# One of two quaternion products' first terms made on TensorE, and the sums behind it regrouped

## The edit

`less_rolled` is the identity minus the identity rolled by 8 columns. One matmul of it with `prod_00` puts a0*b0 - a2*b2 into `ps_c[:, 0]`. In TensorE's slot that matmul stands after `spectrum` and before `t1` (for the first unit, after the first `qkv`). It waits for `prod_00`, for `tripled` of the unit before, and for `sparsed` of two units before. a1*b1 now goes to SBUF (`prod_11`); GpSimd adds it to a3*b3, and VectorE makes c0 with one subtraction (`c0_last`). GpSimd no longer multiplies a2*b2. In VectorE's slot `strike(2, 3)` and `keep` now stand ahead of `square_01`.

```diff
--- before.py
+++ after.py
@@ -156,6 +156,7 @@
         gain = const[:, C_GAIN:C_GAIN + S]
         group = const[:, C_GROUP:C_GROUP + G]
         neg_hartley = sb("neg_hartley", [P, E])
+        less_rolled = sb("less_rolled", [P, E])
         eps_tile = sb("eps_tile", [P, T])
         zeros = sb("zeros", [P, T])
         minus_half = sb("minus_half", [P, NT])
@@ -193,8 +194,9 @@
         turns = sb("turns", [P, 3, S])
         frac = sb("frac", [P, 3, S])
         prod_00 = sb("prod_00", [P, S])
-        square23 = sb("square23", [P, 2, S])
-        sum23 = sb("sum23", [P, S])
+        prod_11 = sb("prod_11", [P, S])
+        square_33 = sb("square_33", [P, S])
+        sum_13 = sb("sum_13", [P, S])
         prod_20 = sb("prod_20", [P, 2, S])
         prod_23 = sb("prod_23", [P, 2, S])
         cross_a = sb("cross_a", [P, 2, S])
@@ -255,7 +257,7 @@
             "ln1_raw ln1_stats ln1_eps ln1_rstd ln1_mr ln1_shift ln1_norm "
             "ln2_raw ln2_stats ln2_eps ln2_rstd ln2_mr ln2_shift ln2_norm "
             "diffed turned rounded fraced cosined wqkv_sb "
-            "placed p00_r p11_r sq23_raw sq23_r p20_r p23_r c1c_r crossa_r crossb_r crossed c23a_r c0a_r c1a_r c1b_r c23b_r "
+            "placed p00_r p11_r sq33_r sum13_r less_rolled_made c0_ps p20_r p23_r c1c_r crossa_r crossb_r crossed c23a_r c1a_r c1b_r c23b_r "
             "c0_made c1_made c23_made tripled spec_ps filter_sb attn_ps x_mid mlp_ps x_ready resulted"
         ).split()}
 
@@ -489,6 +491,19 @@
                                          stop=(k == len(pieces) - 1), skip_group_check=True)
                 return last
 
+            def c0_base(n, first_unit):
+
+                if first_unit != (n.k == 0):
+                    return
+                pe.wait_ge(s["p00_r"], n.through())
+                if n.k == 0:
+                    pe.wait_ge(s["less_rolled_made"], 1)
+                else:
+                    pe.wait_ge(s["tripled"], n.through(1))
+                if n.k >= 2:
+                    pe.wait_ge(s["sparsed"], n.through(2))
+                pe.matmul(ps_c[:, 0], less_rolled[:, :], prod_00[:, :], start=True, stop=True).then_inc(s["c0_ps"], 1)
+
             def projection(n):
                 pe.wait_ge(s["filter_sb"], n.through())
                 out_free("proj", n)
@@ -524,9 +539,11 @@
 
             def slot(at):
                 at(2, spectrum)
+                at(3, c0_base, False)
                 at(4, t1)
                 at(1, fc, 2)
                 at(4, qkv, 0)
+                at(3, c0_base, True)
                 at(4, qkv, 2)
                 at(4, qkv, 1)
                 at(1, sparse_t)
@@ -809,9 +826,9 @@
                 b = quat[:, n.par, :, 1]
                 dve.wait_ge(s["placed"], n.through())
                 dve.wait_ge(s["kd_sb"], n.through())
-                taken(n, "c0a_r", "c1b_r")
+                taken(n, "c0_ps", "c1b_r", "sum13_r")
                 tt(prod_00[:, :], ps_c[:, 2], b[:, 0], ALU.mult).then_inc(s["p00_r"], 1)
-                tt(ps_c[:, 1], ps_c[:, 1], b[:, 1], ALU.mult).then_inc(s["p11_r"], 1)
+                tt(prod_11[:, :], ps_c[:, 1], b[:, 1], ALU.mult).then_inc(s["p11_r"], 1)
 
             def c23_first(n):
 
@@ -821,19 +838,10 @@
                 dve.wait_ge(s[f"rolled{n.par}"], n.pairs(32, 32))
                 tt(ps_c[:, 2:4], ps_c[:, 2:4], b[:, 2:4], ALU.mult).then_inc(s["c23a_r"], 1)
 
-            def c0_first(n):
+            def c1_first(n):
 
                 dve.wait_ge(s["p11_r"], n.through())
-                dve.wait_ge(s["p00_r"], n.through())
-                taken(n, "tripled")
-                if not n.static or n.k >= 2:
-                    dve.wait_ge(s["sparsed"], n.through(2))
-                tt(ps_c[:, 0], prod_00[:, :], ps_c[:, 1], ALU.subtract).then_inc(s["c0a_r"], 1)
-
-            def c1_first(n):
-
-                dve.wait_ge(s["c0a_r"], n.through())
-                tt(ps_c[:, 1, 1:S], ps_c[:, 1, 1:S], prod_00[:, 1:S], ALU.add).then_inc(s["c1a_r"], 1)
+                tt(ps_c[:, 1, 1:S], prod_11[:, 1:S], prod_00[:, 1:S], ALU.add).then_inc(s["c1a_r"], 1)
 
             def c23_second(n):
 
@@ -846,11 +854,11 @@
                 dve.wait_ge(s["c1a_r"], n.through())
                 tt(ps_c[:, 1, 1:S], ps_c[:, 1, 1:S], prod_00[:, 0:S - 1], ALU.subtract).then_inc(s["c1b_r"], 1)
 
-            def c0_second(n):
-
-                dve.wait_ge(s["c0a_r"], n.through())
-                dve.wait_ge(s["sq23_r"], n.through())
-                tt(ps_c[:, 0], ps_c[:, 0], sum23[:, :], ALU.subtract).then_inc(s["c0_made"], 1)
+            def c0_last(n):
+
+                dve.wait_ge(s["c0_ps"], n.through())
+                dve.wait_ge(s["sum13_r"], n.through())
+                tt(ps_c[:, 0], ps_c[:, 0], sum_13[:, :], ALU.subtract).then_inc(s["c0_made"], 1)
 
             def c1_third(n):
 
@@ -967,18 +975,17 @@
                 at(0, finish)
                 at(3, strike, 0)
                 at(1, add_mlp)
-                at(3, c0_second)
+                at(3, c0_last)
                 at(1, stats_1)
                 at(3, triple_products)
                 at(2, strike, 2)
                 at(3, take_top, 1)
                 at(2, take_top, 3)
                 at(3, strike, 1)
+                at(2, strike, 3)
+                at(2, keep)
                 at(4, square_01)
-                at(2, strike, 3)
                 at(4, c23_first)
-                at(2, keep)
-                at(4, c0_first)
                 at(4, c1_first)
                 at(3, spectrum_gain)
                 at(4, c1_second)
@@ -1053,17 +1060,17 @@
                 ready(n)
                 tt(prod_20[:, 1], a[:, 3], b[:, 0], ALU.mult).then_inc(s["p20_r"], 1)
 
-            def square_23(n):
+            def square_3(n):
                 a, b = pair(n)
-                ready(n, "sq23_r")
-                tt(square23[:, 0], a[:, 2], b[:, 2], ALU.mult)
-                tt(square23[:, 1], a[:, 3], b[:, 3], ALU.mult).then_inc(s["sq23_raw"], 1)
-
-            def sum_23(n):
-                pool.wait_ge(s["sq23_raw"], n.through())
+                ready(n, "sum13_r")
+                tt(square_33[:, :], a[:, 3], b[:, 3], ALU.mult).then_inc(s["sq33_r"], 1)
+
+            def sum_with_11(n):
+                pool.wait_ge(s["sq33_r"], n.through())
+                pool.wait_ge(s["p11_r"], n.through())
                 if not n.static or n.k:
                     pool.wait_ge(s["c0_made"], n.through(1))
-                tt(sum23[:, :], square23[:, 0], square23[:, 1], ALU.add).then_inc(s["sq23_r"], 1)
+                tt(sum_13[:, :], square_33[:, :], prod_11[:, :], ALU.add).then_inc(s["sum13_r"], 1)
 
             def product_23(n):
                 a, b = pair(n)
@@ -1106,6 +1113,9 @@
                 if b:
                     inverse_std(1, b - 1, "ln1", b)
             inverse_std(1, B - 1, "ln1", B)
+            pool.wait_ge(s["const_in"], 16)
+            tt(less_rolled[:, HD:E], ident[:, HD:E], ident[:, 0:E - HD], ALU.subtract)
+            tt(less_rolled[:, 0:HD], ident[:, 0:HD], ident[:, E - HD:E], ALU.subtract).then_inc(s["less_rolled_made"], 1)
             def rest_of_start():
                 pool.wait_ge(s["bn_mv_r"], 1)
                 tt(bn_sc[:, 2:3], bn_mv[:, 1:2], eps_tile[0:2 * G, 0:1], ALU.add).then_inc(s["bn_eps_r"], 1)
@@ -1121,9 +1131,9 @@
                 at(3, cross_1b)
                 at(4, difference)
                 at(3, cross_terms)
-                at(3, square_23)
+                at(3, square_3)
                 at(2, rstd_2)
-                at(3, sum_23)
+                at(3, sum_with_11)
 
             run_slots(pool, slot, rest_of_start, (cross_1b,))
```

## What the kernel has to compute

```python
def _to_quaternion(x):
    p1 = jnp.diff(x, axis=1, prepend=x[:, :1])
    p2 = jnp.roll(x, 1, axis=2)
    p3 = jnp.cos(x)
    return jnp.stack([x, p1, p2, p3], axis=-1)

def _hamilton(a, b):
    ...
    return jnp.stack([a0 * b0 - a1 * b1 - a2 * b2 - a3 * b3,   # c0
                      ...], axis=-1)

q, k, v = jnp.split(qkv, 3, axis=-1)
qk = _hamilton(_to_quaternion(q), _to_quaternion(k))
qkv_p = _hamilton(qk, _to_quaternion(v))
```

## Baseline

| what | value |
|---|---|
| median of three runs | 446.76 us |
| profiled execution, its own time | 444.25 us |
| its span in the trace | 442.5 us |
| VectorE (DVE) busy in the span | 379.0 us, 86% |
| ScalarE (ACT) busy | 365.7 us, 83% |
| TensorE (PE) busy | 351.7 us, 79% |
| GpSimd (POOL) busy | 340.1 us, 77% |
| one steady slot, 219.30 to 243.00 us | 23.70 us long |
| busy in that slot | ACT 22.18, DVE 22.26, PE 20.67, POOL 20.54 us |
| TensorE clock granted in that slot | 1.00 |

### One profiled run, no edit

One profiled execution on the slowest core, in us unless ns is written; L12 is line 12 of the kernel. 1 busy time (PEld: TensorE's weight loads), 2 busy tenths in 40 slices (PEclk: granted clock), 3 DMA queues, 4 the chain that ended last, 5 costly groups with the idle time before them and its releaser, 6 DMA issues. The chain is left out here.

```text
span 442.5 us, 6156 instructions
## 1 busy us (share of the span) xinstructions
PE 351.7 (79%) x1436; PEld 194.8 (44%) x1436; DVE 379.0 (86%) x1067; ACT 365.7 (83%) x594; POOL 340.1 (77%) x369
## 2 busy tenths in 40 slices
PE   0665585897988888888979797988888888968865
PEld 0232132363544545363637263544545362727444
DVE  7935878689998999999899999998999999889742
ACT  1397878999898989899999999899989899973540
POOL 3839499689889897989898989889897979794010
PEclk9997988799999999999999999999999999998999
DMA  4265202020301103020203040201002040300001
GB/s 134 73 153 165 72 0 72 1 71 0 74 1 46 27 19 79 0 72 2 72 1 73 0 96 1 72 2 47 25 15 58 0 97 1 73 0 24 0 25 47
DMA packets 10853, 19.81 MB, mean 45 GB/s; under 512 B 1815, under 2 KB 7100, under 8 KB 10818
## 3 DMA queue, kind: packets, MB, share of 16 engines
q1 hardware_dynamic: 10818, 19.43, 17.4%
HBM read 4.74 MB, written 1.05 MB: 13 GB/s over the span
## 5 line engine op out<-in xcount | busy, mean ns | idle before, releaser
L455 PE MATMUL ps_rot<-h,w_fc 128*128 128x512 f32 x128 | 67.7, 632 | 25.2 <-ACT h L557 23.2
L488 PEld LDWEIGHTS ps_out<-w_mlp,hidden 128*128 128x128 f32 x512 | 59.7, 192 | 4.7 <-issue 4.3
L488 PE MATMUL ps_out<-w_mlp,hidden 128*128 128x128 f32 x512 | 59.7, 275 | 0.0
L437 PE MATMUL ps_rot<-h,w_qkv 128*128 128x512 f32 x96 | 54.5, 684 | 5.1 <-ACT h L557 4.6
L557 ACT ACTIVATE hidden<-ps_rot,par_all 128x512 f32<-128x512 f32 x64 | 43.3, 680 | 17.3 <-PE ps_rot L455 17.1
L444 PE MATMUL ps_rot<-h_diff,w_qkv 128*128 128x512 f32 x96 | 48.6, 612 | 6.0 <-ACT quat L557 4.7
L385 PE MATMUL ps_rot<-const,normed 128*128 128x128 f32 x128 | 21.1, 290 | 39.5 <-ACT normed L586 39.5
L586 ACT ACTIVATE normed<-x_stream,shift,rstd 128x128 f32<-128x128 f32 x112 | 45.9, 482 | 6.2 <-POOL shift L1017 6.2
L557 ACT ACTIVATE quat<-ps_rot,par_all 128x512 f32<-128x512 f32 x48 | 32.9, 687 | 16.5 <-PE ps_rot L437 16.5
L1048 POOL TENSOR_TENSOR prod<-quat 128x512 f32<-128x512 f32 x16 | 26.3, 1645 | 25.6 <-DMA quat<-quat 25.6
L476 PE MATMUL ps_spec<-triple,neg_hartley 128*128 128x512 f32 x96 | 45.2, 608 | 0.0
(11 more groups left out here) (134 smaller groups left out, 981.7 us busy)
## 6 DMA issues: line engine op xcount, KB each, us to landing
quat<-quat SPq DMA_DIRECT2D x16, 720.0 KB
x_in<-in_L_attn_x_dram SPq DMA_DIRECT2D x4, 256.0 KB, 4.0
w_fc<-in_L_attn_fc_w_dram SPq DMA_DIRECT2D x4, 256.0 KB, 6.8
x_stream<-x_norm SPq DMA_DIRECT2D x4, 256.0 KB, 5.0
out_dram<-result SPq DMA_DIRECT2D x4, 256.0 KB, 2.3
w_qkv_raw<-in_L_attn_attn_w_dram SPq DMA_DIRECT2D x1, 768.0 KB, 4.6
quat<-quat SPq DMA_DIRECT2D x16, 48.0 KB
const<-shape_constants_dram SPq DMA_DIRECT2D x1, 400.0 KB, 3.4
```

What stands on the lines that cost most here:

```text
L437: pe.matmul(bank(name, n), w_qkv[:, j], h1[:, :], start=True, stop=True).then_inc(s[name + "_ps"], 1)
L455: pe.matmul(bank(name, n), w_fc[:, k * P:(k + 1) * P], h2[:, :], start=True, stop=True).then_inc(s[name + "_ps"], 1)
L488: last = pe.matmul(ps_out[:, i * E:(i + 1) * E], lhs(k, i), w, start=False, stop=(k == len(pieces) - 1), skip_group_check=True)
```

## A guess before measuring

The prediction took a loop of TensorE and ScalarE to set the 23.7 us slot; the added matmul fits its gap and VectorE's saving gives nearly nothing, so 446.3 us, no measurable change, range 442 to 450.5 us.

## On the chip

About level: a run takes 0.45% more time than it did.

The changed kernel takes 446.44 us (median of 20 runs, 444.50 to 449.33); the kernel before, timed beside it, takes 444.74 us (median of 20, 443.12 to 447.27). The ratio is 1.0045 with a 95% interval of 1.0026 to 1.0064: slower by some 2 us, a small loss, but clear of the noise. The profiled execution took 444.50 us, the shortest of its 20, with a span of 442.7 us. So the trace is read for where time moves, and the timed runs for how much.

A forecast was written before the change was run, and what follows sets the result against it.

The forecast's parts named there:

- the slot is a loop of TensorE and ScalarE: In a steady slot of 23.7 us, TensorE idles 1.52 us until ScalarE's normalised tiles let its transposes start at 229.12 us.
- the matmul fits its gap: In TensorE's steady slot, the added float32 matmul takes some 0.9 us between 227.6 and 229.12 us, leaving 0.3 us.
- VectorE gains nothing in a slot: In VectorE's steady slot, one subtraction of 0.70 us goes; VectorE waits longer for TensorE, with nearly none of 11 us returned.
- only the fill and the drain of the pipeline can move, by less than 1 us either way: At the pipeline's start and end, time could move by less than 1 us either way, the slots' loop being unchanged.

## Afterwards

### Why the prediction was right about the slots and wrong about the ends

**Main cause.** The change costs time only while the pipeline fills. GpSimd builds the new matrix `less_rolled` ahead of the first difference that TensorE waits for, in 0.43 + 1.31 us, and of the matmuls added for the first two units (1.69 and 1.02 us) the second stands right ahead of transposes that are ready to go. The build alone, put into the kernel before, made it 0.70% slower. In the changed kernel, with the build moved later, the ratio to the kernel before fell from 1.0052 to 1.0005; with those two matmuls cut from 512 to 32 columns as well, to 0.9956. Each is worth some 2 us, uncertain by about 1.6 us, and against them stand 2.0 us that the rest of the change gives back; the traces show a gain of that size in the drain.

**Right: the slot is a loop of TensorE and ScalarE, and the matmul fits its gap.** Forecast was that ScalarE's normalised tiles release TensorE's transposes in each slot and that the added matmul fits into the 1.52 us in which TensorE idles ahead of them. In the steady slot that was read, its operand was forecast for 227.9 us and the end of its issue for 228.8 us. Shifted by the common lag of 2.41 us the operand was there at 227.77 us and the matmul began at 227.83 us. It took 1.13 us and not 0.9, so 0.17 us of the gap remained and not 0.3. The transposes kept their 229.12 us and the slot its 23.70 us.

**Right in the outcome, wrong in the way: VectorE gains nothing in a slot.** Forecast was that it would save 0.70 us and wait that much longer for TensorE. It saved nothing, because the first sum of c1, with both operands in SBUF, took 1.59 us in place of 0.70 while GpSimd was at work. That this costs nothing in time was shown by letting the sum read PSUM again: it took 0.69 us, VectorE's wait grew from 0.62 to 1.53 us, and the ratio stayed at 1.0053 against 1.0052 of the changed kernel.

**Wrong: "only the fill and the drain of the pipeline can move, by less than 1 us either way".** This is the step that failed. Both moved by more. The fill lost some 4 us in the timed runs (1.7 to 2.2 for the two matmuls, 2.1 to 2.6 for the build), and the drain gave back 1.79 us, from the last triple product but one to its filtered spectrum. The reckoning had put the matmul into a gap of the steady slots and had not asked whether the first units have it; before the change the transposes of the fill followed the spectrum passes with no wait at all. It had not costed the build of the matrix, a step off the slots but right ahead of one that TensorE waits for. And it had counted VectorE's saving for next to nothing in the drain too, where TensorE waited 1.05 us for VectorE before the change and not at all after it.

**The time against the range.** 446.44 us lay close to the 446.3 us forecast, but by luck: the kernel before was timed at 444.74 us beside it and not at the 446.76 us of its first three runs. Against that the change is a loss of 0.45%, where none was forecast.

**What stays open.** No trace shows how the delay of the build reaches the end. In the one profiled execution of the kernel before with only the build added, the difference matmuls came 2.16 us late, but the slots only 0.67 us, while its median is 3.2 us longer. It is also open how much of the fill's cost is the added work's own time and how much the slower clock around it. The six spectrum passes of the first unit took 4.61 us after the change and 4.18 us before, at granted clocks of 0.58 and 0.64 in these stretches, and the kernel with only the build added had a mean granted clock of 0.959 over its 12 runs, the kernel before 0.966 over 35. No run holds the clock fixed. Nor did any run undo only the new order of VectorE's steps, so the split of the drain's 1.79 us between the filled wait (0.88 us) and the dropped subtraction is read from the traces alone. From the MLP sum at 385.33 us (before) to the last one, the six kept executions of the changed kernel and its variants are 1.9 to 2.2 us shorter than that of the kernel before; but the drain of the kernel with only the build added, in which nothing was changed, came out 1.1 us longer.

### What to carry to other kernels

In a software pipeline cost a change three times: in the steady slot, in the fill and in the drain. A gap that hides an added instruction in the slots need not be there for the first units, and the engine that has slack in the slots can be the one that sets the drain. Constants are built where their engine idles, not in front of the first step that another engine waits for: two instructions whose result nobody read made the kernel 0.7% slower.

### What the runs showed of the hardware

A VectorE sum of two SBUF operands and a GpSimd instruction hold each other up. The sum of 511 columns took 1.59 us beside GpSimd's products, 0.75 us once in the drain, and 0.69 us with one operand in PSUM. In the other direction GpSimd's build of 8 columns took 1.31 us against a VectorE sum of 1.63 us, and 0.20 us beside one-column VectorE steps. The Trainium skill says so in "SBUF — State Buffer", section "Who interferes with whom": a VectorE instruction with two SBUF inputs contends with a GpSimd instruction that reads SBUF, and issue order decides who blocks. This case's traces agree, in both directions, with the numbers above.

What was not expected is what this does to a start of small steps. GpSimd sums and products of 128x4 elements that took 0.20 us in other places took 0.51, 0.71 or 1.29 us beside VectorE's bias work, so that with the build gone from its early place the first difference still came 10.40 us behind TensorE's first instruction in one execution (24.42 - 14.02) and 8.84 us behind it in another (22.59 - 13.75). Later in the fill another such step (`shift`, ahead of the transposes that wait for ScalarE) took 0.20 us in one execution of the changed kernel and 1.87 us in the next, though VectorE's step of 1.74 us began 0.07 us behind it in both (75.75 - 75.68 and 74.96 - 74.89); in the kernel before it took 1.81 us. The difference of 1.61 us makes up nearly all of the 1.67 us that the first of these executions took back in the fill; single executions of one kernel can differ by this much.
